# Layer one of a graph network: transposed node blocks loaded from a turned copy of x

### Which function is being tuned?

```python
def _layer(h, efeat, src, dst, W1, b1, W2, b2, W3, b3):
    m = (h[src] + efeat) @ W1 + b1
    score = jnp.sum(h[dst] * m, axis=-1)
    smax = segment_max(score, dst)
    w = jnp.exp(score - smax[dst])
    denom = segment_sum(w, dst)
    neigh = segment_sum(w[:, None] * m, dst) / jnp.maximum(denom, 1e-30)[:, None]
    self_msg = h @ W2 + b2
    iso_msg = h @ W3 + b3
    self_msg = jnp.where((deg == 0)[:, None], iso_msg, self_msg)
    x = self_msg + neigh
    return jnp.where(x >= 0, x, x * NEG_SLOPE)

h = _layer(x, edge_attr_128, src, dst, layer-one weights)
h = _layer(h, edge_attr_128, src, dst, layer-two weights)
x = layernorm(x + h)
...
```

### Which lines change?

A copy of x with rows and columns exchanged, 128 by 50,048 and zero beyond column 50,000, is given to the program as a further input. In layer one SP loads `hT` from it, four blocks (256 KB, 2 KB for each partition) at a time, 8 blocks behind its own position. The product that reads `hT` waits for this load, and the transpose on PE and the copy on ACT are left out of layer one. The load of `hb` now waits for the one-hot product that reads it rather than for the transpose. Layer two is as it was.

```diff
-            fast_layer(nc, l, hin, hout, src, ea, d, tables["dst"], lay[l], consts, has_edge)
+            fast_layer(nc, l, hin, hout, src, ea, d, tables["dst"], lay[l], consts, has_edge, None if l else xT)
...
+        s_hT = [sem(f"hT{k}") for k in range(RING // HG)]
...
-                        wait_apart(sp, s_T, first.count(HG - HB))
+                        wait_apart(sp, s_X if turned is not None else s_T, first.count(HG - HB))
...
+                def nodes_turned(first):
+                    if first.exists(RING):
+                        wait_apart(sp, s_O, first.count(HG - RING))
+                    column = first.number * P
+                    count = min(HG, NB - first.number)
+                    sp.dma_start(hT[:, first.slot:first.slot + count, :],
+                                 turned[:, column:column + count * P].rearrange("f (b p) -> f b p", p=P)).then_inc(s_hT[first.slot // HG], 16)
...
                     if (n + AHEAD).exists():
                         window(n + AHEAD)
+                    first = group_at(n, -8, HG)
+                    if turned is not None and first:
+                        nodes_turned(first)
                     store(n - (SUM + 2))
...
-                    if n.exists():
+                    if turned is None and n.exists():
                         nodes_out(n)
...
+                    if turned is not None and v % HG == 0:
+                        pe.wait_ge(s_hT[v // HG], n.dma_count())
                     T.matmul(pO[v % 2][:, 0:2 * P], hT[:, v, :], w23[:, :], start=True, stop=False, skip_group_check=True)
...
-                    if n.exists():
+                    if turned is None and n.exists():
                         nodes_T(n)
...
+    x_turned = _np.zeros((P, NPAD), _np.float32)
+    x_turned[:, 0:N] = _np.asarray(inputs["x"]).T
```

More of the change, by code:

```diff
@@ L113, with build @@
 TANH_C = [1.0, -1 / 3, 2 / 15, -17 / 315, 62 / 2835, -1382 / 155925]
-def build(nc, x, src, dst, ea, ew, W1a, b1a, W2a, b2a, W3a, b3a, W1b, b1b, W2b, b2b, W3b, b3b, out):
+def build(nc, xT, x, src, dst, ea, ew, W1a, b1a, W2a, b2a, W3a, b3a, W1b, b1b, W2b, b2b, W3b, b3b, out):
     dram = lambda name, shape, dt: nc.dram_tensor(name, shape, dt, kind="Internal").ap()
@@ L1066, in written_turns, with fast_layer @@
         body(Block_(k // ring, k % ring, ring, total))
-def fast_layer(nc, l, hin, hout, src, ea, d, tab, weights, consts, has):
+def fast_layer(nc, l, hin, hout, src, ea, d, tab, weights, consts, has, turned):
     W1, b1, W2, b2, W3, b3 = weights
@@ L2284 @@
     arrays, args = {}, []
+    x_turned = _np.zeros((P, NPAD), _np.float32)
+    x_turned[:, 0:N] = _np.asarray(inputs["x"]).T
+    arrays["in_x_turned_dram"] = x_turned
+    args.append(nc.dram_tensor("in_x_turned_dram", x_turned.shape, _mybir.dt.from_np(x_turned.dtype), kind="ExternalInput").ap())
     for name in _INS:
```

### What did one profiled run look like?

How to read it: one execution, slowest core, us unless ns; L and a number is a source line. 1 busy time by engine, 2 the same in 40 slices (tenths; PEclk the granted TensorE clock), 3 DMA queues, 4 the chain that set the end, 5 groups by cost and what they waited for, 6 DMA issues and landing times. The chain is left out here.

```text
span 3233.9 us, 73716 instructions
## 1 busy us (share of the span) xinstructions
PE 2282.0 (71%) x16370; PEld 1911.0 (59%) x16370; DVE 2665.3 (82%) x13178; ACT 1274.3 (39%) x5090; POOL 2091.8 (65%) x2385
## 2 busy tenths in 40 slices
PE   2699999999976999999998635455550555555552
PEld 1488888888864888888887512222220555554542
DVE  6399999999983988998997769999991587877877
ACT  0344444444423444444454203333330244454545
POOL 1888777777408888887883017777775777766600
PEclk9999999999997999999999855555555787686875
DMA  1688877878636888887886234444422778787763
GB/s 37 181 237 235 234 232 232 235 226 239 193 106 181 234 235 230 245 240 224 238 242 176 75 116 160 160 152 147 149 97 67 200 197 234 203 225 214 198 172 111
DMA packets 601935, 607.14 MB, mean 188 GB/s; under 512 B 115570, under 2 KB 544804, under 8 KB 595354
## 3 DMA queue, kind: packets, MB, share of 16 engines
q1 hardware_dynamic: 548826, 523.48, 54.2%
q0 software_dynamic: 52672, 78.97, 9.7%
HBM read 419.48 MB, written 182.65 MB: 186 GB/s over the span
## 5 line engine op out<-in xcount | busy, mean ns | idle before, releaser
L1967 PE MATMUL r_p<-r_xg,r_A 128*128 128x128 f32 x2352 | 394.6, 338 | 362.1 <-DVE r_A L1839 362.1
L1967 PEld LDWEIGHTS r_p<-r_xg,r_A 128*128 128x128 f32 x2352 | 363.8, 245 | 393.1 <-DVE r_A L1839 393.0
L1284 POOL DMA_INDIRECT q_hs<-h,q_idx x392 | 426.7, 1089 | 201.4 <-DMA q_idx<-in_src_dram 135.6
L1796 POOL DMA_INDIRECT r_xa<-xtab,r_idx x392 | 435.8, 1112 | 181.6 <-issue 120.3
L1560 PE MATMUL q_pX<-q_hb,q_onehot 128*96 128x128 f32 x3128 | 483.6, 277 | 78.3 <-DVE q_prod L1343 75.9
L598 POOL DMA_INDIRECT src_sorted<-src_recs,p_pos x392 | 400.5, 1022 | 202.6 <-issue 105.5
L1394 DVE TENSOR_SCALAR q_A<-iota_n,q_place,q_acol 96x128 f32<-96x128 f32 x1564 | 522.5, 384 | 0.0
L1284 POOL DMA_INDIRECT q_hs<-in_x_dram,q_idx x392 | 408.2, 1041 | 161.8 <-DMA q_idx<-in_src_dram 96.7
L1581 PE MATMUL q_pO<-q_m,q_A 97*128 97x128 f32 (+1 forms) x3128 | 481.4, 276 | 0.0
L1467 ACT COPY q_mt<-q_pM 128x128 f32<-128x128 f32 (+1 forms) x784 | 207.8, 265 | 687.4 <-PE q_pM L1548 682.4
L1575 PE MATMUL q_pO<-q_w,q_hT 128*128 128x256 f32 x1564 | 473.1, 384 | 2.5 <-DVE q_pre L1401 1.3
(11 more groups left out here) (273 smaller groups left out, 4771.3 us busy)
## 6 DMA issues: line engine op xcount, KB each, us to landing
q_m<-g SPq DMA_DIRECT2D x782, 96.0 KB
h<-q_o SPq DMA_DIRECT2D x194, 256.0 KB
q_eg<-in_edge_attr_dram SPq DMA_DIRECT2D x96, 512.0 KB, 4.0
g<-q_mt SPq DMA_DIRECT2D x96, 512.0 KB
r_xg<-xs SPq DMA_DIRECT2D x196, 198.0 KB
q_rows<-rows SPq DMA_DIRECT2D x196, 192.0 KB
xtab<-p_a SPq DMA_DIRECT2D x12, 2112.0 KB
xs<-r_xa SPq DMA_DIRECT2D x48, 528.0 KB
```

The lines of the kernel that those rows point to most:

```text
L1284: pool.indirect_dma_start(out=hs[0:p, r, c, :], out_offset=None, in_=hin, in_offset=bass.IndirectOffsetOnAxis(ap=idx[0:p, r, c:c + 1], axi ...
L1796: pool.indirect_dma_start(out=xa[0:p, r, c, :], out_offset=None, in_=xtab, in_offset=bass.IndirectOffsetOnAxis(ap=idx[0:p, r, c:c + 1], ax ...
L1967: last = nc.tensor.matmul(pR[k][:, h * P:(h + 1) * P], A[:, k, j, h * P:(h + 1) * P], xg[:, k, j, 0:P], start=(j == 0), stop=(j == SJ - 1))
```

### What were the times without the change?

| what | value |
|---|---|
| median time | 3220.87 us (3218.0 to 3229.15) |
| profiled execution: time, span | 3235.66 us, 3233.9 us |
| busy over the span: PE, DVE, ACT, POOL | 2282.0 us (71%), 2665.3 us (82%), 1274.3 us (39%), 2091.8 us (65%) |
| layer one, steady part | about 200 to 900 us of the span |
| moved by DMA over the span | 607.14 MB, mean 188 GB/s |

### What happened to the run time?

Slower: a run takes 1.9% more time than it did.

The changed kernel takes 3282.07 us (median; 3277.8 to 3290.35) against 3221.85 us for the kernel before, measured beside it: a ratio of 1.0187, with a 95% interval of 1.0158 to 1.0216. It is 60 us slower by the medians. The two profiled executions differ by only 43 us (spans of 3277.1 and 3233.9 us), since the profiled one of the kernel before took 14 us more than its median and that of the kernel after 3 us less.

The account below looks back on a forecast made before the run. The prediction took VectorE to bound layer one: 3220.87 us, less 3 for start and tail, plus 6 for the added loads, gave about 3224 us, with a range of 3206 to 3258.

Parts of the forecast that it names:

- VectorE is the bound, and that what it waits for is small: Layer one: VectorE busy 98.35 and 95.07 us in two 100 us stretches, waiting 0.6 us for TensorE, at most 11.7 for rows.
- the transposes and copies are off the path: Layer one: removing about 107 us each of TensorE and ScalarE work recovers at best a few us of start and tail.
- The way to a faster time that the prediction named: Layer one: with 13% less work TensorE lets VectorE close half its idle time, 12 us, giving 3209 us; faster 0.2.
- the added loads cost 0 to 10 us, through longer queues: Layer one: 25.6 MB more loads raise the transfer share to about 0.91, rows come later; 6 us entered the sum.
- the transfer engines saturate: Layer one: transfers saturate below a share of 0.91 and set the pace, 3240 to 3265 us; likelier than the gain; slower 0.36.

### Why was the prediction wrong?

**The main cause.** SyncE's instruction stream was nearly full before the change, and the change lengthened it, so that its loads and stores came late for VectorE. Between 250 and 800 us of the profiled execution SyncE had 2.02 us of work for each block of 128 nodes (DMA issues, value loads, semaphore steps) at a pace of 2.08 us for a block; with the change it had 2.15 us of work at a pace of 2.18. With the new loads cut to 32 bytes for each partition, so that only their issues were left, the kernel still took 1.0080 times the time before. With the new and the plain node loads both issued by ScalarE, and all the new bytes still moved, SyncE's work fell to 1.92 us for a block and the whole loss was gone: 0.9995 times the time before, against 1.0187 for the change as it stands.

**That VectorE is the bound, and that what it waits for is small, fell short.** VectorE was indeed busy 98 and 95 us in two stretches of 100 us, and it waited only 0.6 us in 550 for TensorE. But the prediction looked for rivals of VectorE only among the engines whose busy time the profile lists. SyncE is not in that list. Its issues follow each other in the timeline with little slack, and the trace showed it waiting only 8.1 us in 550. The 11.7 us in which VectorE waited for a load of rows was a sign of this. That load was issued 5.4 us at the median ahead of the instruction that reads it and took 4.6 us to land; with the node loads of the old kernel moved to ScalarE it was issued 8.4 us ahead, VectorE's waits for rows disappeared, and the kernel took 0.9976 times the time before, at a pace of 2.04 us.

**That the transposes and copies are off the path was right as far as the time goes.** With the transposes left out and neither new issues nor new bytes after the first eight loads, the kernel took 1.0004 times the time before (0.9992 to 1.0016). So taking away TensorE's 72 us and ScalarE's 72 us in 550 us did not shorten the execution. The way to a faster time that the prediction named, TensorE letting VectorE close half of its idle time for 12 us, is refuted by the same run: VectorE's idle time in the steady part did shrink (a pace of 2.04 us for a block against 2.08), but in the same trace the layer lost it again at its start and end.

**That the added loads cost 0 to 10 us, through longer queues, is the step that failed.** It counted bytes and put the issue at nothing. The new loads cost about 60 us by the medians. The issues alone, with the loads cut to 32 bytes for each partition, cost 0.8%, some 26 us: one issue takes SyncE 375 ns at the median, and with its semaphore steps about 0.5 us, 98 times. That sums to more than 26 us; part of it went into SyncE's longer gaps, which shrank from 15.5 to 7.5 us in 550. The bytes alone, with the issues moved to ScalarE, cost 0.9%. Together on SyncE they cost 1.9%.

**How the bytes cost time is only in part shown.** With the new loads on ScalarE, SyncE had the issue count of before, yet its work for a block rose from 2.02 to 2.08 us, since its own issues took 420 ns on average against 402, and its value loads 467 against 439. The transfers themselves also took longer, as the prediction had feared: from issue to landing a load of rows took 4.80 us against 4.56 before, and a store of results 5.67 against 4.15 (medians over the transfers whose sixteen landing signals all stand in the trace, 59 of 64 and 64 of 66 loads, 49 of 64 and 39 of 66 stores). When SyncE was given slack on top, by moving the node loads to ScalarE as well, a load of rows took just as long to land, 4.98 us, but it was issued 7.0 us ahead of its use and not 5.8, and the same bytes cost nothing. So in these runs the bytes cost time where SyncE issued late. What lengthens SyncE's instructions is not settled: busier transfer engines and the sharing of issue with ScalarE were not told apart. In the trace ScalarE's loads run on a queue of their own, so moving the node loads also took bytes out of SyncE's queue; whether this helped was not tried separately.

**That the transfer engines saturate was named as the stronger risk, and is refuted at this rate.** The prediction held that 292 GB/s would fill the engines and that their share would go to 0.91. The estimate was sound: in the kernel with both loads on ScalarE they moved 272 GB/s at a share of 0.94, at the pace of VectorE. In the slow kernel they only reached 248 to 253 GB/s, at a share of 0.85 to 0.88, so they had room left.

**VectorE's waits for data were a symptom.** With the rows loaded eight blocks earlier, the 26.0 us of waits for rows in 550 us turned into 26.0 us of waits for stores, SyncE stayed about as full as it was (2.13 us of work at a pace of 2.16), and the time was still 1.0130 times that before (1.0094 to 1.0166).

The Trainium skill, on the page "DMA: Bandwidth & Descriptors" (section "Issuing engines are not separate DMA queues"), says that issuing from several engines saves only the sequencer's time for the issue, "which is usually small relative to the DMA itself". The first half fits these runs: with the new loads moved to ScalarE the bytes stayed the same and SyncE's work fell from 2.15 to 2.08 us for a block. An issue is small beside its transfer here too, 0.40 us on average against 4.9 us from issue to landing for a load of rows in the changed kernel. Yet 2.43 issues for a block, with the value loads and semaphore steps between them, filled SyncE and set the pace.

### What carries over to other kernels?

Before a DMA is added, add up what the issuing engine does for one step of the pipeline, issues, value loads and semaphore steps alike, and hold it against the pace; an engine that the busy table leaves out can be the one that is full. A wait "for a DMA" is followed back to when that DMA was issued and what its queue's engine did just before, since data that comes late may have been asked for late. Where the issuing engine is full, loads can be moved to an engine with idle time, here ScalarE, busy 38 to 50 us in 100. In this kernel that took back about as much for the new loads alone (1.0088 times the time before) as cutting their bytes (1.0080), and all of the loss with the node loads as well (0.9995); leaving out arithmetic on TensorE and ScalarE bought nothing.

### What did the runs show of the hardware?

- In the kernel before, SyncE's value loads of a window start took 439 ns on average from 250 to 800 us, with a median of 273 ns: 64 of 266 took over 600 ns, and these made 53 of their 117 us. One value load for each block cost SyncE about as much as one DMA issue (402 ns on average).
- With the new and the node loads issued by ScalarE, the sixteen transfer engines sustained a busy share of 0.94 to 0.95 and 272 to 273 GB/s over two stretches of 100 us, with VectorE at 99.5 and 99.8 us in 100 and no loss of time.
- In the changed kernel, pieces of 2,048 bytes from the turned copy, a row of which is 200,192 bytes long, took 109 ns each on average (95 at the median), against 28 ns for the 512-byte pieces of the same kernel: the turned layout moved 18.7 bytes for each ns of an engine, the 512-byte pieces 18.0.
